# First layer of a four-layer graph network: the rank-one and row terms as one nine-row product, the sum over weighted inputs taken further on GpSimd, and two maxima moved

## The diff under test

The rank-one term, the row term and the bias become one product over nine rows per row block. Its left factor holds si of both batches and a column of ones, each in three copies (high part, low part, high part); it is transposed by TensorE and copied by ScalarE. Its right factor holds the vectors (high, high, low), made by one product over `lhs` and one over the bias, copied by ScalarE and corrected by VectorE. The residual x is no longer in the product: VectorE adds it where it added `row`. GpSimd halves the weighted inputs down to one block (pairs 0 and 1) or two (pairs 2 and 3). The order within a pair is new: in pairs 1 to 3 five hops run before the first closing product, and VectorE does part of the maxima behind `other_factor`. Two maxima move from before the squares to the fifth and sixth square. The bias of layer 2 and the weights of layer 3 are loaded later, and the latter are prepared in the last pair of layer 2.

```diff
@@ -102,17 +102,17 @@
         a_sd = sb("a_sd", [P, 2])
         w_r = sb("w_r", [P, 1])
         gb = sb("gb", [P, 1])
-        g_i = sb("g_i", [P, 1])
         bias0 = sb("bias0", [P, D])
-        bias2 = sb("bias2", [P, D])
         w2 = sb("w2", [P, 3, D])
-        w3 = sb("w3", [P, 4, D])
-        s_j = sb("s_j", [P, NB, S, 1])
+        w3_plain, w3_r = twice("w3", 4 * D)
+        w3 = w3_plain[:].rearrange("p (k d) -> p k d", k=4)
+        s_ij = sb("s_ij", [P, NB, S, 2])
         x_sum = sb("x_sum", [P, S, 2])
-        u_sb = sb("u_sb", [P, S])
-        mix = sb("mix", [P, S, D])
-        row = sb("row", [P, S, D])
-        y_t = row
+        row_plain, row_r = twice("row", S * D)
+        y_t = row_plain[:].rearrange("p (s d) -> p s d", s=S)
+        lhs = sb("lhs", [P, S, 3, 32])
+        fac_r = sb("fac_n", [P, NB * 32], F32R)
+        flags = sb("flags", [P, 2])
         turned, turned_r = twice("turned", 4 * P)
         dst_t = turned[:, 0:S * P].rearrange("p (s c) -> p s c", s=S)
         shift_t = turned[:, S * P:2 * S * P].rearrange("p (s c) -> p s c", s=S)
@@ -150,6 +150,19 @@
         TILES = 4
+        RANKS, PLACES = 9, 3 * 32
+        fac_plain = fac_r[:].bitcast(F32)
+        fac_n = fac_plain.rearrange("p (n c) -> p n c", n=NB)
+        fac_nr = fac_r[:].rearrange("p (n c) -> p n c", n=NB)
+        fac_t = w3_r[0:PLACES, 0:3 * P].rearrange("p (g c) -> p g c", g=3)
+        rhs_r = row_r[0:PLACES, :]
+        rhs = rhs_r.bitcast(F32)
+        bias2 = lhs[:].rearrange("p s g c -> p (s g c)")[:, 0:D]
+        lhs_rows = lhs[:, :, :, 0:RANKS].rearrange("p s g (a b) -> p s g a b", b=3)
         def pair_of(p):
             return xq[p // 2][:, :, 2 * (p % 2):2 * (p % 2) + 2, :]
...
@@ -228,8 +241,8 @@
         SQ_TILES = {0: (0, 1), 1: (2, 3), 2: (4, 5), 3: (6, 7), 6: (8, 9), 7: (10, 11), 8: (12, 13), 9: (14, 15)}
         SQ_SHIFT = {3: 3, 5: 4, 10: 5, 13: 6}
-        SQ_MAXIMA = (1, 2, 5, 7, 0, 0, 0, 2, 3, 7, 0, 3, 1, 3, 0, 0)
-        MAXIMA_BEFORE = 4 * NB - 2
+        SQ_MAXIMA = (1, 2, 5, 7, 1, 1, 0, 2, 3, 7, 0, 3, 1, 3, 0, 0)
+        MAXIMA_BEFORE = 4 * NB - 4
         assert MAXIMA_BEFORE + sum(SQ_MAXIMA) == B * NB
         def last_row(q, ib):
...
+        PARTS = (1, 1, 2, 2)
         HOP_TILES = {0: (3, 4), 1: (5, 6), 2: (7,), 4: (8, 9), 5: (10, 11), 6: (12, 13), 7: (14, 15)}
         x0_in = [[sem(f"x0_in{s}{half}") for half in range(2)] for s in range(S)]
...
@@ -520,6 +537,8 @@
             spread_dst(7)
             shift_to_row(5)
             shift_to_row(6)
+            sp.wait_ge(sum_ready, PAIRS)
+            sp.dma_start(bias2, b_cheb.partition_broadcast(P)).then_inc(bias_in, 16)
             sp.wait_ge(at_saved, 32 * NB)
             for n in range(NB):
                 sp.wait_ge(unit_ready, place["sq", 2 * NB - 2 + n // 4] + 1)
@@ -531,6 +550,8 @@
             shift_to_row(7)
             for b in range(2 * S, B):
                 next_batch(b)
+            sp.wait_ge(tile_free, NB * B)
+            sp.dma_start(conv_all, w_conv.rearrange("i o k -> i (o k)")).then_inc(conv_in, 16)
...
@@ -609,31 +630,38 @@
                                                     w0[:], start=True, stop=True)
                         ready(last, "v", p, s, g)
-            def input_sums(p):
-                b = bank("mix", p)
-                pe.wait_ge(freed["a"], order[place["x", p, S - 1, 1]])
-                for s in range(S):
-                    for half in range(2):
-                        last = nc.tensor.matmul(ring[:, b, s * D:(s + 1) * D],
-                                                x_sum[:, s, half:half + 1].to_broadcast([P, P]), w0[:, 0:D],
-                                                start=(half == 0), stop=(half == 1))
-                ready(last, "mix", p)
+            def turn_factors(p):
+                pe.wait_ge(fac_made, p + 1)
+                if p > 0:
+                    pe.wait_ge(fac_done, p)
+                for g in range(3):
+                    n = min(3, NB - 3 * g) * 32
+                    last = nc.tensor.transpose(att[0:n, 2, g * P:(g + 1) * P],
+                                               fac_plain[:, 3 * g * 32:3 * g * 32 + n], ident[:])
+                last.then_inc(fac_turned, 1)
             def weighted_inputs(p):
                 pe.wait_ge(z_ready, p + 1)
                 for s in range(S):
-                    for n in range(4):
+                    for n in range(PARTS[p]):
                         last = nc.tensor.matmul(att[:, 0, s:s + 1], weighted(p)[:, s, n, :], h_ext[:, 0, 0, D:D + 1],
-                                                start=(n == 0), stop=(n == 3))
+                                                start=(n == 0), stop=(n == PARTS[p] - 1))
                 last.then_inc(u_ready, 1)
-            def weighted_sums(p):
-                pe.wait_ge(u_copied, p + 1)
+            def other_factor(p):
+                pe.wait_ge(bias_made, 1)
+                if p > 0:
+                    pe.wait_ge(rhs_done, p)
+                to = att[0:PLACES, 1, 0:S * D].rearrange("p (s d) -> p s d", s=S)
+                nc.tensor.matmul(to, ident[:, 0:PLACES], bias0[:].unsqueeze(1).broadcast_to([P, S, D]),
+                                 start=True, stop=False, skip_group_check=True)
+                pe.wait_ge(lhs_made, p + 1)
                 for s in range(S):
-                    last = nc.tensor.matmul(att[:, 1, s * D:(s + 1) * D],
-                                            u_sb[:, s:s + 1].to_broadcast([P, P]), w0[:, 0:D], start=True, stop=True)
+                    last = nc.tensor.matmul(to[:, s, :], lhs[:, s, :, :].rearrange("p g c -> p (g c)"), w0[:, 0:D],
+                                            start=False, stop=True, skip_group_check=True)
                 last.then_inc(sum_ready, 1)
             def relation_hop(p, ib):
@@ -648,14 +676,14 @@
                                          v[:, jb, :, :].rearrange("p s d -> p (s d)"),
                                          start=(jb == 0 and n == 0), stop=False)
-            def relation_mix(p, ib):
+            def rank_one(p, ib):
                 b = place["row", p, ib] % RING
                 if ib == 0:
-                    pe.wait_ge(freed["d"], order[place["mix", p]])
-                for s in range(S):
-                    last = nc.tensor.matmul(ring[:, b, s * D:(s + 1) * D], x_t0(p)[:, s, ib * P:(ib + 1) * P],
-                                            mix[:, s, :], start=False, stop=(s == S - 1))
-                ready(last, "row", p, ib)
+                    pe.wait_ge(fac_done, p + 1)
+                    pe.wait_ge(rhs_done, p + 1)
+                rows = slice(32 * (ib % 3), 32 * (ib % 3) + RANKS)
+                ready(nc.tensor.matmul(ring[:, b, 0:S * D], fac_t[rows, ib // 3, :], rhs_r[rows, :],
+                                       start=False, stop=True), "row", p, ib)
             def turn(p, s):
...
@@ -830,56 +858,57 @@
                 if s == 0:
                     pe.wait_ge(w0_in, 48)
                 values(0, (s,))
-            input_sums(0)
             for ib in range(4):
                 transposes_adj(ib)
-            for ib in range(0, NB, 2):
+            relation_hop(0, 0)
+            turn_factors(0)
+            relation_hop(0, 1)
+            weighted_inputs(0)
+            other_factor(0)
+            relation_hop(0, 2)
+            for ib in range(3):
+                rank_one(0, ib)
+            pe.wait_ge(att_in, 48)
+            ready(nc.tensor.transpose(ring[:, bank("wt"), 0:P], w1[:, 0:D], ident[:]), "wt")
+            transposes_adj(4)
+            for ib in range(3, NB):
                 relation_hop(0, ib)
-                relation_hop(0, ib + 1)
-                if ib == 0:
-                    weighted_inputs(0)
-                relation_mix(0, ib)
-                relation_mix(0, ib + 1)
-                if ib == 0:
-                    pe.wait_ge(att_in, 48)
-                    ready(nc.tensor.transpose(ring[:, bank("wt"), 0:P], w1[:, 0:D], ident[:]), "wt")
-                    weighted_sums(0)
-                    transposes_adj(4)
-                if ib == 2:
+                rank_one(0, ib)
+                if ib == 3:
                     pe.wait_ge(wt_done, 1)
                     ready(nc.tensor.matmul(ring[:, bank("wsd"), 0:2], att_w_t, a_sd[:], start=True, stop=True), "wsd")
-                    transposes_adj(5)
-                    transposes_adj(6)
-                if ib == 4:
-                    transposes_adj(7)
+                if ib < 6:
+                    transposes_adj(ib + 2)
+                if ib == 5:
                     transposes_x(1, 0)
             transposes_x(1, 1)
             for p in range(1, PAIRS):
                 values(p)
-                input_sums(p)
                 if p > 1:
                     turn_dst(S * p - S - 1)
-                for ib in range(0, 6, 2):
+                for ib in range(4):
                     relation_hop(p, ib)
```

(219 more changed lines are left out.)

9 lines of the change are left out of this document (2 added, 7 removed).

## What the kernel has to compute

```python
# layer 0
sj = inputs @ w_j;  si = inputs @ w_i
res = si[:, :, None] + sj[:, None, :] + relation[None] * w_r + g_b
agg = einsum('bij,bjd->bid', res, inputs)
x = layernorm(x + agg @ weight + bias)
# layer 1: graph attention, softmax over the neighbours (adj > 0)
# layer 2: two hops with adj, relu(x @ Theta1 + bias)
# layer 3: two chains of three hops with adj, weighted sum
...
```

## Where the time went without the edit

| | before |
|---|---|
| median of 3 runs | 863.23 us |
| profiled execution | 862.41 us, span 860.3 us |
| TensorE matmul busy | 845.1 us (98%), 6131 instructions |
| VectorE busy | 556.9 us (65%) |
| ScalarE busy | 287.4 us (33%) |
| GpSimd busy | 178.1 us (21%) |

### Its profile

How to read it: one execution, slowest core, us unless ns; L and a number is a source line. 1 busy time by engine, 2 the same in 40 slices (tenths; PEclk the granted TensorE clock), 3 DMA queues, 4 the chain that set the end, 5 groups by cost and what they waited for, 6 DMA issues and landing times.

```text
span 860.3 us, 14993 instructions
## 1 busy us (share of the span) xinstructions
PE 845.1 (98%) x6131; PEld 792.9 (92%) x6131; DVE 556.9 (65%) x1374; ACT 287.4 (33%) x588; POOL 178.1 (21%) x238
## 2 busy tenths in 40 slices
PE   8999999999999999999999999999999999999996
PEld 7999999989888899999999999999988888888885
DVE  4577588998899976787678768551433244335555
ACT  5152625264262352425452544342123133210000
POOL 4144425141242530231023102210110000002222
PEclk9999999999999999999999999999999999999998
DMA  7533324055666795200210000000940000490123
GB/s 267 137 136 129 118 98 149 26 216 177 228 238 243 238 310 166 69 8 1 75 50 26 1 1 2 1 2 1 288 105 1 1 1 1 129 248 15 33 66 98
DMA packets 80595, 88.09 MB, mean 102 GB/s; under 512 B 3760, under 2 KB 68336, under 8 KB 79504
## 3 DMA queue, kind: packets, MB, share of 16 engines
q1 hardware_dynamic: 70144, 53.32, 21.0%
q0 software_dynamic: 9664, 33.69, 11.1%
q10 hardware_dynamic: 720, 0.13, 0.1%
HBM read 54.53 MB, written 32.60 MB: 101 GB/s over the span
## 4 chain that ended last, share of the span: by engine, by line
PE 75%; DVE 14%; DMA 5%; ACT 3%; issue 1%; POOL 1%; SPq 0%; POOLq 0%; DVEq 0%; ACTq 0%
PE ring L749 16%; PE att L698 11%; PE ring L773 10%; PE ring L810 9%; PE ring L647 9%; PE ring L712 5%; PE ring L718 3%; DVE r_plain L1338 3%; DVE r_plain L1335 3%; DVE unwanted_plain L1316 2%; PE ring L785 2%; PE ring L796 2%; PE ring L674 2%; PE ring L656 1%; ACT r_plain L1038 1%
## 5 line engine op out<-in xcount | busy, mean ns | idle before, releaser
L749 PE MATMUL ring<-r,at_hi 128*128 128x256 f32 x1024 | 191.8, 288 | 0.0
L749 PEld LDWEIGHTS ring<-r,at_hi 128*128 128x128 f32 x1024 | 159.0, 192 | 0.0
L749 PE MATMUL ring<-r,at_lo 128*128 128x256 f32 x512 | 144.9, 283 | 0.0
L698 PE MATMUL att<-h_ext_plain,r_plain 128*128 128x129 f32 x1024 | 122.4, 276 | 1.7 <-ACT r_plain L1038 1.3
L698 PEld LDWEIGHTS att<-h_ext_plain,r_plain 128*128 128x128 f32 x1024 | 118.3, 192 | 3.5 <-ACT r_plain L1038 3.1
L1038 ACT ACTIVATE r_plain<-r_plain,e_d 128x1024 f32<-128x1024 f32 x64 | 73.4, 1150 | 101.1 <-DVE r_plain L1338 101.1
L749 PEld LDWEIGHTS ring<-r,at_lo 128*128 128x128 f32 x512 | 97.9, 191 | 0.0
L647 PE MATMUL ring<-r,at_hi 128*128 128x256 f32 x512 | 94.4, 286 | 0.5 <-DVE xq L1297 0.3
L1616 POOL TENSOR_TENSOR neg_m<-mv,minus_t 128x8 f32<-128x8 f32 x24 | 13.0, 540 | 359.6 <-DVE mv L1365 170.4
L1316 DVE CUSTOM_DVE_ANT_0 unwanted_plain<-r_plain 128x1024 bf16<-128x1024 bf16 x64 | 84.1, 1315 | 1.4
L773 PE MATMUL ring<-at_hi,r 128*128 128x512 f32 x256 | 82.2, 395 | 0.4
(11 more groups left out here) (152 smaller groups left out, 1446.2 us busy)
## 6 DMA issues: line engine op xcount, KB each, us to landing
r_plain<-shift_row SPq DMA_DIRECT2D x8, 1024.0 KB, 5.3
plain_kept<-r POOLq DMA_DIRECT2D x16, 512.0 KB, 5.0
square_kept<-r POOLq DMA_DIRECT2D x32, 256.0 KB, 4.0
r_plain<-in_adj_dram SPq DMA_DIRECT2D x8, 512.0 KB, 8.9
transposed_kept<-at_hi POOLq DMA_DIRECT2D x8, 512.0 KB, 4.3
transposed_kept<-at_lo POOLq DMA_DIRECT2D x8, 512.0 KB, 4.9
r_plain<-dst_row SPq DMA_DIRECT2D x8, 512.0 KB, 4.1
r_plain<-in_adj_dram POOLq DMA_DIRECT2D x8, 512.0 KB, 5.0
```

What stands on the lines that cost most here:

```text
L698: last = nc.tensor.matmul(att[:, k0, k * (D + 1):(k + 1) * (D + 1)], pt(g)[:, (b0 + k) * P:(b0 + k + 1) * P], h_ext[:, b % S, jb, :], star ...
L749: nc.tensor.matmul(ring[:, b, 0:S * D], a[:, jb, ib * P:(ib + 1) * P], z(hop, lo)[:, jb, :], start=(jb == 0 and n == 0), stop=False)
```

## Measured

New time over old: 1.0021, so close to no change.

The changed kernel took 865.63 us (median of 20 runs, 862.5 to 867.15), the kernel before 862.96 us (20 runs). By these medians it is 2.7 us slower. The ratio of the mean times is 1.0021, with a 95% interval of 1.0012 to 1.0031, which is 1.9 us: a little slower either way, where 854 us was predicted.

A forecast was written before the change was run, and what follows sets the result against it. TensorE was taken to bound the kernel where the change acts: 25 us go, 8.8 us come, 16 us net, less 7 us of waits, leaves about 9.5 us. Predicted 854 us, range 849 to 860.

The forecast's parts named there:

- 16 us of work: TensorE, where it is the chain: 25 us of instructions go and 8.8 us come, 16 us net.
- 7 us of new waits: TensorE's waits given back: 4 us of round trips and about 3 us at the sixth hop of pairs 2 and 3.
- the nine-row product: TensorE: 32 nine-row products of 256 columns come, 3.7 us in all.
- the clock: TensorE's clock is granted in full before the change, so nothing is to be had there.
- the 4 us of round trips: Each pair: TensorE waits for lhs from VectorE, and its sixth hop for a freed bank; 1 us a pair.
- VectorE's own work: VectorE: its work hardly changes, apart from two maxima moved to the squares, where it has a little room.
- the sixth hop of pairs 2 and 3: It waits for two or three late maxima before VectorE's first add, 1 to 3 us a pair, about 3 us.
- the work saved: TensorE: mix 14.9 us, input sums 3.7, 40 weighted-input products 4.6, weighted sums 1.9; 25 us gone.
- The right factor: TensorE: 16 instructions (1.9 us) and 8 of double width (about 1.8 us) come for it.
- The rival that the prediction named: VectorE sets pairs 2 and 3 and the squares after; waits 17 us, time 865 us; slower had chance 0.05.

## Looking back

### Why the prediction was wrong

The prediction said that TensorE bounds the first layer, that it loses 16 us of work, gets 7 us of new waits, and that the kernel falls from 863 to 854 us. The kernel rose to 865.6 us. TensorE does set the pace of the layer, as said. The main cause of the outcome is that the net work removed was 10.9 us in place of 16, and that 8.0 us of new waits and 5.0 us for steps at the lower clock took more than that. This is the account of two profiled executions, in which the layer ends 2.1 us later.

Two steps of the prediction failed most: it priced the nine-row product as an ordinary one (4.1 us too low), and it put the clock at nothing, since the clock was granted in full before the change (5.0 us). The sum of the new waits, 8.0 us for 7, came out nearly right by luck. Of the 4 us of round trips about 1.5 came, while 2.8 us more at the start and 1.4 us ahead of the first hops were not in the sum.

Three single causes were then taken away on the chip:

- **The nine-row product was taken for an ordinary one.** The prediction gave each of the 32 the mean of 0.116 us, 3.7 us in all. They cost 7.8 us. A single one among products of 128 rows makes the step ahead of it 209 ns in place of 120 and its own 307. With the same product over all 128 rows (and GpSimd's first product held back in both kernels, as in the next point) both were about 0.12 us, and the kernel took 857.4 us in place of 862.6. TensorE's steps became 6.6 us shorter in the profiles, 4.0 us by the form and 2.6 by the clock. This is the largest error in a term that had a price. The Trainium skill states in TensorEngine Tiling (Array Packing), Key Properties, that "Changing tiling mode (not just tile) drains the TensorE" and that different tiles can run in parallel. The trace fits both: a single product pays on both sides (89 ns ahead of it, and a step of 307 ns), and of five in a row the first three start within 7 ns of each other.
- **A wait at the start was not foreseen.** The prediction took VectorE's own work as hardly changed and put 1 us of round trips on each pair. But VectorE now makes the small factors ahead of the low parts of the adjacency, at the moment when GpSimd weights the inputs. A subtract of 128 x 16 took 1.79 us and two adds of 128 x 9 took 1.96 us, each until a GpSimd product of 1.9 us ended, where they take 0.19 and 0.33 us with no GpSimd beside them. TensorE waited 3.8 us in place of 1.0 and then ran at the lower clock for 5.3 us. With GpSimd held back until the factors were made, the wait was 0.2 us, the lower clock at the start was gone, and the kernel took 862.6 us, 3.0 less (2.2 by the mean times).
- **The maxima behind the right factor: foreseen, but not their price.** The prediction gave 1 to 3 us of wait to the sixth hop of pairs 2 and 3; it was 0.65 and 2.51 us. It left out that TensorE came back from the longer wait at the lower clock. With the three maxima of pair 3 left out (and GpSimd held back at the start) the wait was 0.4 us, the clock stayed up, and the kernel took 857.9 us in place of 862.6 (3.7 us less by the mean times). That is up to 4.75 us for 2.1 us of wait, in a kernel that ran 6.1 us at the lower clock behind it; 3.9 us of VectorE's work went too, which may have helped. Putting them behind the adds instead was no cure. The kernel took 870.0 us, and its profile shows why: the adds of the next rows came later, and two other steps waited 1.7 us each for them.

Smaller terms: the work saved was also 1.1 us less than thought (24.0 us for 25.1), since the mean over a stretch is not the step of these products (0.112 us) nor of the one-column ones. The sums of the inputs had stood where TensorE otherwise waits for VectorE's low parts of the values; with them gone, three waits of 0.26 to 0.78 us, 1.4 us in all, appeared ahead of the first hop of pairs 1 to 3. The right factor cost 4.3 us for 3.7.

The rival that the prediction named, VectorE and not TensorE sets pairs 2 and 3, gave 865 us (its own terms, 16 us less and 17 more, come to 864). That is near the measured time, but as a statement on the amount of VectorE's work it is not borne out. With GpSimd's products left out of pairs 1 to 3, VectorE got back 10 us of its factors and 6 us of its maxima, and the wait of pair 3 stayed at 2.49 us; the kernel took 861.6 us in place of 862.6, which is not clear of the noise. It is the order that makes TensorE wait: VectorE stands idle, or held up, until the weighted inputs are ready, and does three maxima after that.

On what held VectorE up, the Trainium skill says in SBUF — State Buffer, SBUF: two separate sides, that VectorE and GpSimd share a pair of ports as an exclusive lock, which a VectorE operation takes in a 2-port mode or with two SBUF inputs (these only against a GpSimd operation that reads SBUF). The trace agrees that the small instructions end with the GpSimd ones: two products ran from 14.95 to 18.74 us, the subtract ended at 16.90 and the adds at 18.85. That it takes two inputs was my reading, and it fell: with one tensor and a per-partition scalar the two adds still took 2.0 us. For the form with two tensors they may still be the reason; this was not shown. Whether the rewritten form runs in a 2-port mode, which the page would ask for, no run here shows.

What stays open: behind layer 0 the changed kernel loses up to 2 us more (2.1 us behind at the first square, 4.1 at the end of the profiled span). 1.4 us of it is two waits of attention tiles at 318 to 321 us, 1.0 and 0.4 us, against 0.1 before. The two maxima moved to the squares may do that, but this wasn't tried. What parts the two clusters of the changed kernel's runs is open in part. The lower cluster has the higher mean clock, 0.996 or 0.997 against mostly 0.991 to 0.995, so it spent less time at the lower level, but the runs without a profile do not tell where. Filling the wait at the start with idle products gave a profile at full clock from 20 to 40 us and 864.3 us, a time that does not differ from the changed kernel's beyond the noise. Why the lower clock follows a wait in one kernel and not in another stays open too. Behind a wait of 2.5 us at the same place TensorE was at the lower level for 2.9 us in the changed kernel and for 6.1 us with GpSimd held back, and not at all in two profiles, with the start filled and with the adds rewritten.

### What to carry to other kernels

Price a product by its shape and its neighbours: a few contracted rows between full products cost three times their steady step here, and grouping them, or padding them to all rows, took that away. A wait of TensorE can be worth more than its length, since the lower clock may follow: 2.1 us less of wait went with up to 4.75 us less of time. It does not always follow: two of the profiles here have a wait of 2.5 us at the same place and full clock behind it. Before work is put ahead of or behind a hand-over, write down who waits for the next thing on that engine, and what the other engines do beside it at that moment; maxima moved past one wait came back at two others.

### What the runs showed of the hardware

- A 128 x 9 or 128 x 16 VectorE instruction from SBUF took up to 1.8 us while GpSimd ran a 128 x 1024 product of 1.9 us, and 0.16 to 0.19 us without; maxima over 1024 columns took 3.42 and 2.19 us in place of 1.22 while GpSimd ran sums of such products. An instruction that reads PSUM (the low parts of the adjacency, 0.6 us) ran beside GpSimd's sums at its usual pace.
- Nine-row products at partitions 0, 32 and 64 start 3 to 4 ns apart, and five of them take 0.50 us where five of all rows take 0.75; a single one costs 0.40 us more than none where one of all rows costs 0.12.
- TensorE came out of a wait of 2.5 us at the lower clock, with steps of 213 ns in place of 120, for 2.9 us here and for 6.1 us in the kernel with GpSimd's first product held back (a mean clock of 0.91 and 0.92 over two stretches of 20 us). In three other kernels waits of 2.35, 2.51 and 2.52 us at the same place had no such stretch behind them (the closing product over all rows, the adds with one tensor, the start filled). The lines of the changed kernel:

```profile
158.74 0.50 PE L685 MATMUL ring<-row,w 9*128 9x256 f32 x5
161.75 0.80 PE L675 MATMUL ring<-r,at_hi 128*128 128x256 f32 x2 [2.51 <-DVE xq L1368]
162.34 0.41 PE L675 MATMUL ring<-r,at_lo 128*128 128x256 f32 x1
162.56 0.63 PE L675 MATMUL ring<-r,at_hi 128*128 128x256 f32 x2
...
164.83 0.28 PE L675 MATMUL ring<-r,at_lo 128*128 128x256 f32 x1
164.94 0.40 PE L675 MATMUL ring<-r,at_hi 128*128 128x256 f32 x2
```

The same pair of hop products that shows 0.63 us from 162.56 us on shows 0.40 us from 164.94 us on.
